# Rotary parts for eight heads at once through DRAM, and three score banks shared with turned maxima

### Which function is being tuned?

```python
kv_c = x @ W_kv;  kv_c = kv_c * rsqrt(mean(kv_c**2) + EPS) * g_kv     # rank 32
q_c = x @ W_q                                                          # rank 64
k = concat([heads(kv_c @ W_kdec, 8), apply_rope(heads(x   @ W_krope, 32))])
q = concat([heads(q_c  @ W_qdec, 8), apply_rope(heads(q_c @ W_qrope, 32))])
# apply_rope(x) = x * cos + concat([-x2, x1]) * sin, with x1, x2 the halves of the 32 features
out = softmax(causal(q @ k.T / sqrt(40))) @ heads(kv_c @ W_vdec, 8)
x = x + out @ W_o
```

### What does the change do?

Rotary products are made for two units (eight heads) at a time. The weights are ordered by halves, so that the 128 columns of one product hold the first (or second) halves of eight heads. Each product is multiplied with both cosine and sine on VectorE, and GpSimd makes the two rotated halves by a subtraction and an addition. The four parts (high and low of two halves) are stored to a DRAM tensor `rope`, and two large DMAs per unit and side bring them to the `stack`, in place of twelve small copies. The content parts are stored once and read twice. In PSUM, the bank of the turned maxima joins the banks for maxima (three instead of two), and the turned maxima take places in the ring of the three score banks. Products, sums and transfers get new places in the order of the slots.

```diff
+TURNS = {(0, 2): (2, False), (0, 5): (3, False), (2, 2): (4, False), (3, 2): (5, False), (4, 4): (6, False),
+         (6, 0): (7, False), (6, 4): (0, True), (7, 2): (1, True)}
+AHEAD = 2
...
+    scores, turns, e = {}, {}, 0
+    for s in range(ITEMS):
+        c, j = s // HG, s % HG
+        for k in range(SLOTS):
+            for kt in SCORES[c][k]:
+                scores[before(c, j) + kt], e = e, e + 1
+            if (s, k) in TURNS:
+                turns[TURNS[s, k][0]], e = e, e + 1
+    return scores, turns, e
...
+PAIRS = UNITS // 2
+GROUPS = 4 * PAIRS
+
+
+
+PRODUCTS = [{(0, 3): (0, 0), (1, 1): (0, 1), (2, 0): (1, 0), (2, 4): (1, 1), (5, 5): (2, 0), (6, 3): (2, 1)},
+            {(0, 2): (3, 0), (0, 5): (3, 1)}]
+TURNED = [{(0, 3): (0, 0, 0), (0, 5): (0, 0, 1), (1, 1): (0, 1, 0), (1, 3): (0, 1, 1),
+           (2, 0): (1, 0, 0), (2, 2): (1, 0, 1), (2, 4): (1, 1, 0), (3, 0): (1, 1, 1),
+           (5, 5): (2, 0, 0), (6, 1): (2, 0, 1), (6, 3): (2, 1, 0), (6, 5): (2, 1, 1)},
+          {(0, 2): (3, 0, 0), (0, 4): (3, 0, 1), (0, 5): (3, 1, 0), (1, 1): (3, 1, 1)}]
...
+def next_pair(u):
+
+    return u // 2 + 1
...
-    con = nc.dram_tensor("content", (6, DH * H, B * T), F32, kind="Internal").ap()
+    con = nc.dram_tensor("content", (4, DH * H, B * T), F32, kind="Internal").ap()
+    rope = nc.dram_tensor("rope", (2 * PAIRS, 2, 4 * HG * (R // 2), T), F32, kind="Internal").ap()
...
-        rot = [[sb(f"rot_{a}{p}", [P, T], F32R) for p in "hl"] for a in "kq"]
+        rot = sb("rot", [P, 4, T], F32R)
...
-        MX, ST = bank[0:2], bank[2:5]
-        PV, MT, WK = bank[5], bank[6], bank[7]
+        MX, ST = [bank[0], bank[1], bank[6]], [bank[4], bank[2], bank[3]]
+        PV, WK = bank[5], bank[7]
...
+            def store_rope(n, i):
+
+                c, cols = n % NC, slice(CH * (n % NC), CH * (n % NC) + CH)
+                sp.wait_ge(l_ready, 2 * n + 2)
+                sp.dma_start(rope[n // NC, i].rearrange("(x r) t -> r x t", x=4)[:, :, cols],
+                             rotated(n)[64 * i:64 * i + 64, :, cols].bitcast(F32)).then_inc(rope_st[i][c], 16)
+
+            def load_rope(v, a):
+
+                m, i = v // 2, v % 2
+                wait(sp, st_done, PER_UNIT * (v - 1))
+                for c in range(NC):
+                    sp.wait_ge(rope_st[i][c], 16 * (2 * m + (2 if i else a + 1)))
+                rows = rope[2 * m + a, i].rearrange("(e j) t -> e j t", j=HG)
+                both, again = ((0, 2 * R), (R, 0))[a]
+                dst = (ks, qs)[a][v % 2]
+                sp.dma_start(dst[both:both + 2 * R, :, :].bitcast(F32), rows).then_inc(ld_stk[v % 2], 16)
+                sp.dma_start(dst[again:again + R, :, :].bitcast(F32), rows[0:R]).then_inc(ld_stk[v % 2], 16)
...
-            for j in range(HG):
-                load_rotary(0, j, 0)
+            store_rope(0, 0)
+            store_rope(1, 0)
             store_content(0)
+            load_rope(0, 0)
             store_content(1)
-            load_rotary(0, 0, 1)
+            store_rope(2, 0)
+            store_rope(3, 0)
+            load_content(0)
+            load_rope(0, 1)
             load_latents(2)
             load_latents(3)
+            for n in range(4):
+                store_rope(n, 1)
...
+                    if not last and u % 2 == 0:
+                        if s < 2:
+                            sp.wait_ge(st_done, PER_UNIT * u + 4 * s + 1)
+                            load_rope(u + 1, s)
+                        if s == 2:
+                            sp.wait_ge(st_done, PER_UNIT * u + 4 * s + 1)
+                            load_content(u + 1)
+                        if s in (3, 5) and more:
+                            for i in range(2):
+                                store_rope(n + s // 2 - 1, i)
+                    if not last and u % 2 == 1:
+                        if s == 0:
+                            load_rope(u + 1, 0)
+                            for i in range(2):
+                                store_rope(n + 2, i)
+                        if s == 1:
+                            load_content(u + 1)
+                        if s == 2:
+                            for i in range(2):
+                                store_rope(n + 3, i)
+                        if s == 3:
+                            load_rope(u + 1, 1)
...
-            def rotary_sum(v, i):
-
-                pool.wait_ge(wk_free, 8 * v + 2 * i + 2)
-                pool.tensor_tensor(out=t1[:, i % 3, :], in0=t1[:, i % 3, :], in1=t2[:, :],
-                                   op=ALU.add).then_inc(s_ready, 1)
-
-            def rotary_low(v, i):
-
-                a, c = i // 2, i % 2
-                pool.wait_ge(h_ready, 4 * v + i + 1)
-                pool.tensor_tensor(out=rot[a][1][:, CH * c:CH * c + CH], in0=t1[:, i % 3, :],
-                                   in1=rot[a][0][:, CH * c:CH * c + CH].bitcast(F32),
-                                   op=ALU.subtract).then_inc(l_ready, 1)
+            def rotary_sum(n, h):
+
+                o = 2 * n + h
+                pool.wait_ge(wk_free, 4 * n + 3 + h)
+                pool.tensor_tensor(out=t1[:, o % 3, :], in0=t1[:, o % 3, :], in1=t2[:, :],
+                                   op=(ALU.subtract, ALU.add)[h]).then_inc(s_ready, 1)
+
+            def rotary_low(n, h):
+
+                o, cols = 2 * n + h, slice(CH * (n % NC), CH * (n % NC) + CH)
+                pool.wait_ge(h_ready, o + 1)
+                pool.tensor_tensor(out=rotated(n)[:, 2 + h, cols], in0=t1[:, o % 3, :],
+                                   in1=rotated(n)[:, h, cols].bitcast(F32), op=ALU.subtract).then_inc(l_ready, 1)
...
-            def rotate(v, q, src):
-
-                i, k = q // 2, q % 2
-                c = i % 2
-                dst, tab_r = ((t1[:, i % 3, :], cos), (t2[:, :], sin))[k]
-                dve.wait_ge(wk_full, 8 * v + q + 1)
-                if k == 0:
-
-                    wait(dve, l_ready, 4 * v + (0, -2, -1, 1)[i])
+            def rotate(n, h, k, src):
+
+                o, c = 2 * n + k, n % NC
+                dst = t2[:, :] if h else t1[:, o % 3, :]
+                tab_r = (cos, sin)[h ^ k]
+                dve.wait_ge(wk_full, 2 * n + h + 1)
+                if h == 0:
+
+                    wait(dve, l_ready, o - 2)
                 else:
-                    wait(dve, s_ready, 4 * v + i)
+                    wait(dve, s_ready, o)
...
-            def project(v, q, dst):
-
-                i, k = q // 2, q % 2
-                a, c = i // 2, i % 2
-                t = slice(T * (v // G) + CH * c, T * (v // G) + CH * c + CH)
+            def project(n, h, dst):
+
+                m, a, c = n // 4, n // 2 % 2, n % 2
+                t = slice(T * (m // 2) + CH * c, T * (m // 2) + CH * c + CH)
                 if a == 0:
-                    mm = pe.matmul(dst[:, :], wkr[:, k, :], xnT[:, t], start=True, stop=True)
+                    mm = pe.matmul(dst[:, :], wkr[:, h, :], xnT[:, t], start=True, stop=True)
                 else:
 
-                    pe.matmul(dst[:, :], wqh[:, k, :], qcT[:, t], start=True, stop=False)
-                    mm = pe.matmul(dst[:, :], wql[:, k, :], qcT[0:RQ, t], start=False, stop=True)
+                    pe.matmul(dst[:, :], wqh[:, h, :], qcT[:, t], start=True, stop=False)
+                    mm = pe.matmul(dst[:, :], wql[:, h, :], qcT[0:RQ, t], start=False, stop=True)
...
-                wait(pe, mrow_ok, 8 * u + m)
-                pe.transpose(MT[0:KT, 0:P], m4[:, j, :], ident[:, :]).then_inc(mt_done, 1)
+                wait_bank(turn_entry(u, m))
+                pe.transpose(ST[turn_entry(u, m) % len(ST)][0:KT, 0:P], m4[:, j, :], ident[:, :]).then_inc(mt_done, 1)
...
+                        if next_pair(u) < PAIRS and (s, k) in PRODUCTS[u % 2]:
+                            g, h = PRODUCTS[u % 2][s, k]
+                            n = 4 * next_pair(u) + g
+                            if (g, h) == (0, 0):
+
+                                pe.wait_ge(ld_wr, 32 * (next_pair(u) + 1))
                                 wait(pe, att_ok, 2 * (u - 1))
-                                if u == G + 1:
-                                    pe.wait_ge(attT_ok, 2)
-                                if u == FREE:
-                                    pe.wait_ge(x2T_ok, 2)
-                            if q == 4:
-                                pe.wait_ge(wql_ok, u + 2)
-                            if (u, q) == (FREE, 1):
-                                pe.wait_ge(route, 2)
-                            if (u, q) == (FREE, 6):
-                                pe.wait_ge(route, 18)
-                            pe.wait_ge(wk_free, 8 * (u + 1) + q)
-                            project(u + 1, q, WK)
+                            if (g, h) == (2, 0):
+                                pe.wait_ge(wql_ok, next_pair(u) + 1)
+                                wait(pe, att_ok, 2 * u)
+                            if u == G + 1:
```

(114 more changed lines are left out.)

116 lines of the change are left out of this document (53 added, 63 removed).

### What did one profiled run look like?

One profiled execution on the slowest core, in us unless ns is written; L12 is line 12 of the kernel. 1 busy time (PEld: TensorE's weight loads), 2 busy tenths in 40 slices (PEclk: granted clock), 3 DMA queues, 4 the chain that ended last, 5 costly groups with the idle time before them and its releaser, 6 DMA issues.

```text
span 583.0 us, 10164 instructions
## 1 busy us (share of the span) xinstructions
PE 512.4 (88%) x2770; PEld 312.0 (54%) x2770; DVE 379.9 (65%) x1083; ACT 305.7 (52%) x755; POOL 251.6 (43%) x428
## 2 busy tenths in 40 slices
PE   1999789899899899999798699899888868999991
PEld 1556344445445445545445363453442758999990
DVE  7351678678688578778478557887842346555652
ACT  2723146736737636737634743475672444666650
POOL 7343046345255245354245114556620016777441
PEclk9975589999999899999999988999978779999996
DMA  5059925817707807618606520468251001153113
GB/s 170 19 133 293 310 58 136 206 23 173 191 6 172 196 2 179 139 22 193 155 10 153 128 53 3 109 138 327 59 152 40 1 15 37 57 157 123 51 52 121
DMA packets 43446, 66.52 MB, mean 114 GB/s; under 512 B 14912, under 2 KB 27456, under 8 KB 43168
## 3 DMA queue, kind: packets, MB, share of 16 engines
q1 hardware_dynamic: 40384, 60.59, 40.2%
q0 software_dynamic: 2496, 5.15, 2.7%
q10 hardware_dynamic: 512, 0.13, 0.1%
HBM read 26.10 MB, written 16.99 MB: 74 GB/s over the span
## 4 chain that ended last, share of the span: by engine, by line
PE 63%; DVE 14%; DMA 7%; issue 6%; SPq 4%; ACT 4%; POOL 1%; ACTq 0%; DVEq 0%; POOLq 0%
PE bank L1407 12%; PE bank L1442 11%; PE bank L1428 9%; PE bank L1335 5%; PE bank L1647 5%; DVE m L1016 4%; DMA stack<-mrow 3%; DVE bank L1021 3%; PE bank L1639 3%; SPq L443 2%; PE bank L1339 2%; ACT probs L791 2%; PE bank L1626 1%; DMA stack<-content 1%; PE bank L1632 1%
## 5 line engine op out<-in xcount | busy, mean ns | idle before, releaser
L791 ACT ACTIVATE probs<-bank 128x512 f32<-128x512 f32 (+3 forms) x384 | 171.6, 491 | 144.8 <-PE bank L1428 142.3
L1407 PE MATMUL bank<-stack 120*128 120x512 f32 (+2 forms) x384 | 152.3, 406 | 16.7 <-DVE m L1021 8.1
L1428 PE MATMUL bank<-stack 121*128 121x512 f32 (+2 forms) x384 | 153.0, 429 | 7.5 <-DMA stack<-mrow 4.7
L680 POOL TENSOR_SCALAR_AFFINE_SELECT probs<-probs 128x128 f32<-128x128 f32 x256 | 73.6, 300 | 142.7 <-ACT probs L791 140.3
L1407 PEld LDWEIGHTS bank<-stack 120*128 120x128 f32 x384 | 74.9, 196 | 100.7 <-DVE m L1021 40.3
L1016 DVE TENSOR_REDUCE m<-bank 128x1 f32<-128x512 f32 x128 | 88.0, 688 | 20.6 <-PE bank L1407 19.9
L1428 PEld LDWEIGHTS bank<-stack 121*128 121x128 f32 x384 | 72.1, 196 | 53.6 <-ACT probs L791 31.3
L1021 DVE CUSTOM_DVE_ANT_0 bank<-bank,mask 128x128 f32<-128x128 f32 (+3 forms) x128 | 62.4, 506 | 34.7 <-PE bank L1407 33.9
L1442 PE MATMUL bank<-probs,vals 128*9 128x512 f32 (+3 forms) x768 | 83.7, 515 | 0.1
L1021 DVE CUSTOM_DVE_ANT_0 bank<-bank,mask,m 128x128 f32<-128x128 f32 (+3 forms) x128 | 71.0, 555 | 14.8 <-PE bank L1407 6.3
L1261 DVE TENSOR_TENSOR hid<-bank,sg 128x352 f32<-128x352 f32 x46 | 24.1, 523 | 34.9 <-ACT sg L908 33.2
(11 more groups left out here) (173 smaller groups left out, 725.5 us busy)
## 6 DMA issues: line engine op xcount, KB each, us to landing
stack<-rot_kh SPq DMA_DIRECT2D x64, 128.0 KB, 2.4
stack<-rot_qh SPq DMA_DIRECT2D x64, 128.0 KB, 2.4
stack<-content SPq DMA_DIRECT2D x16, 384.0 KB
stack<-rot_kl SPq DMA_DIRECT2D x32, 128.0 KB, 2.4
content<-probs SPq DMA_DIRECT2D x8, 512.0 KB, 5.4
stack<-rot_ql SPq DMA_DIRECT2D x32, 128.0 KB, 2.5
gu_in<-gate_up SPq DMA_DIRECT2D x8, 352.0 KB, 6.0
slot_x<-empty SPq DMA_DIRECT2D x4, 520.0 KB, 4.4
```

What stands on the lines that cost most here:

```text
L680: pool.affine_select(out=tri_p, in_=tri_p, compare_op=ALU.is_ge, fill=0.0, base=0, pattern=[[1, P]], channel_multiplier=-1).then_inc(maske ...
L791: act.activation(probs[c][:, j, p_off(c, kt):p_off(c, kt) + width], ST[(before(c, j) + kt) % len(ST)][:, at:at + width], ACT.Exp, scale=SC ...
L1407: pe.matmul(MX[n % len(MX)][:, 0:width], qs[p][0:QK, j, q0:q0 + P], ks[p][0:QK, j, k0:k0 + width], start=True, stop=True).then_inc(mx_done, 1)
L1428: pe.matmul(ST[n % len(ST)][:, 0:width], ks[p][0:QK + 1, j, P * kt:P * kt + P], qs[p][0:QK + 1, j, q0:q0 + width], start=True, stop=True). ...
```

### What were the times without the change?

| | before |
|---|---|
| time, median of 3 (lowest to highest) | 585.29 us (579.42 to 586.14) |
| profiled execution: its time, its span | 584.87 us, 583.0 us |
| TensorE busy | 512.4 us (88%) |
| VectorE, ScalarE, GpSimd busy | 379.9, 305.7, 251.6 us |
| mean granted clock of TensorE | 0.918 |
| DMA moved | 66.52 MB in 43446 packets |
| chain that ended last | PE 63%, DVE 14%, DMA 7%, issue 6%, SPq 4%, ACT 4% |

### What did the forecast say?

The prediction took TensorE to bound the attention loop, with VectorE close behind. It summed 585 - 28 (products) - 5 (third bank) + 2 (VectorE) + 8 (start) + 1 (rows of maxima) = 563 us, range 547 to 579.

### Did it help?

Run time went up by 10.4%.

The changed kernel took 640.81 us (637.12 to 642.31, 4 runs) beside 583.88 us (579.42 to 586.14, 4 runs) for the kernel before: ratio 1.1038, 95% interval 1.0982 to 1.1094. It is slower by a tenth; the ratio is formed from the fast runs, and the quotient of the two medians is 1.0975. The profiled execution had a span of 635.2 us, 52.2 us more than the 583.0 us of before.

What follows compares the result with a forecast made beforehand.

Steps and rivals of the forecast that it cites:

- Sixteen key and sixteen query products fewer save 28 us on TensorE's path, less 2 us for VectorE: Attention loop: 24 products instead of 56 save 33 us of TensorE time, 28 us on the path; busier VectorE returns 2.
- The 39 us from which VectorE was judged: Attention loop: VectorE, busy 35 of 45 us before, was expected to rise towards 35 of 39 us, giving back 2 us.
- The third bank for maxima gives back 5 us: Attention loop: a third bank for maxima should recover about half of TensorE's 10.2 us of waits for them, 5 us.
- The larger transfers delay the rows of maxima by 1 us in all: Attention loop: larger transfers may delay the rows of maxima, which cost 4.7 us before, by 1 us more.
- The start becomes 8 us longer: Before the first maxima: longer GpSimd chain and DRAM round trip, less saved sync queue issues, counted as 8 us longer.
- My two named reasons: Start: sixteen GpSimd operations instead of eight, 10 us more; rotary rows through DRAM, 2 MB of stores costing 8 us.
- The way to a slower kernel that the prediction named: Start grows by 10 + 15 us, bursts delay rows of maxima 28 us, ending about 605 us; slower by over 2%: 0.07.

### Why was the prediction wrong?

The prediction was 563 us, faster by 22 us; the kernel took 640.8 us, slower by 57 us. The main cause is in the transfers. In the loop, 2 KB rows of maxima, without which an item's scores cannot start, came up to 12 us after their issue because bulk transfers had the DMA engines full. With the loop's rotary transfers left out and the content loads and the banks put back, the loop took 341.2 us instead of 378.4 us: these three parts cost 37 us, more than the fewer products gave. Undone alone they give 17, 28 and 15 us, together more than 37, so they overlap. The largest, the content rows, is one that the prediction did not speak of: with their stores and loads put back alone the kernel took 607.7 us (ratio 1.040 instead of 1.104). The other large piece is the start, which is 33 us longer.

Point by point:

- *Sixteen key and sixteen query products fewer save 28 us on TensorE's path, less 2 us for VectorE.* The mechanism is right and the size nearly: busy time of the products fell by 32 us, and with the other three parts of the loop undone, so that nothing else delayed the rows of maxima, the loop was 21.8 us shorter than before (363.0 to 341.2 us), where 26 us had been counted. (The 39 us from which VectorE was judged is too short: 33 us off a loop of 364 us make 45 us into about 41.)
- *The third bank for maxima gives back 5 us.* This step failed. The waits for the maxima did fall, from 10.2 to 2.3 us. But the turned maxima now share the ring of score banks, and three of the eight turns come later. With the former banks and slots put back alone, the waits for maxima were back and the kernel took 619.7 us (ratio 1.066), faster than as changed; before the fifth item of a unit, where most waits for rows stand, these fell from 26.7 to 10.3 us. With the former slots alone and the ring kept it took 632.8 us (ratio 1.084), so the slots are the smaller share. Of the ring's share the trace shows 5.6 us, in which scores waited for ScalarE to take turned maxima out of the shared bank; the rest stays open. A wait that I saw was bought off with one that I didn't look for.
- *The larger transfers delay the rows of maxima by 1 us in all.* This step failed as well. I had read 4.7 us of waits over the whole loop and added 1 us; they became 35.6 us. The trace of before already had rows that took 4 to 5 us to land in the chain; that was the sign of how little room they had. Without the loop's rotary transfers the loop fell by 17 us; with the same bytes in pieces of a head the waits for the rows fell from 35.6 to 9.4 us, but the operands of the next unit then came late and the loop stayed at 377.6 us.
- *What was not in the sum at all: the content rows.* In the loop this cost most: 28 us when they alone are put back, and 14.6 us (355.8 to 341.2) when the rotary transfers and the banks are undone already. The same 768 KB per unit moved as before, but in four transfers of 256 and 128 KB, of which two read the same DRAM rows as the other two. With nothing else under way they took 10 us instead of 6. Their 4 KB packets took up to 1.27 us instead of about 335 ns, first with 15 to 16 of them in flight, more than the 12 of before, and in the end with some 8; and a row of maxima issued meanwhile landed after 9.93 us, its packets moving when the content was nearly through. Too few in flight is therefore not all of it. Whether reading the same rows again or the other split of the rows makes the packets slow was not tried.
- *The start becomes 8 us longer.* Right in sign, four times too small: first score at 104.8 instead of 71.4 us. From the traces, the first store of content is issued at 57.7 instead of 41.5 us (16 us); from there to the first chunk for the maxima it takes 34.9 instead of 20.7 us (14 us), with the DMA engines 0.98 busy and TensorE waiting 20.1 us for the first unit's last rotary load; and the first row of maxima goes out behind a load of weights from DRAM that ScalarE waits for until 100.5 us (3 us). My two named reasons are small: without the round trip through DRAM, and so without 2 MB of stores, the first score came 1 us earlier, with GpSimd's sums moved to VectorE 2 us earlier. The doubled chain of engines ahead of the content parts as a whole, and the volume and order of the other transfers behind it, remain; which of them rules was not settled.

The way to a slower kernel that the prediction named (a start longer by 25 us, rows late by 28 us in all) was the right kind: the start grew by 33 us and the waits for rows by 31 us, most of it inside the loop. It got a chance of 0.07, because the costs of transfers were taken from averages over the loop rather than from the few moments at which a small transfer meets a large one.

The single differences of 1 to 2% among the runs (the slots alone, the pieces, the two of the start) are too small to be divided further.

The Trainium skill's page "DMA: Bandwidth & Descriptors" says, in the part on queues, rings and completion order, that an engine takes turns between queues only after a whole packet, of many descriptors. The delay here, about 9 us from issue to the first packet record of a 2 KB row on a queue of its own, is in keeping with that, and shows that a queue of its own does not make a small transfer prompt. The Trainium skill's page "DMA: Bandwidth & Descriptors" also says, in the part on why a DMA increments its semaphore by 16, that the number of engines of a transfer is the largest number up to 16 that divides the slowest dimension of both its sides; for the 24 rows of the former content load that would be 12. The trace agrees, with 12 packets in flight. The 8 rows of the new second load would by that rule have 8 engines; the some 8 packets in flight at the end of the new loads agree too, but no run here isolates what that costs.

### What carries over to other kernels?

When a change makes transfers fewer and larger, look for the smallest transfer that the critical engine waits for, and compare the time it has from issue to use with the time for which the large ones fill the DMA engines; an average DMA share of 0.5 says nothing about that. Price every transfer that the diff touches, also one that seems to be only rearranged: the content rows, the same number of bytes in another split and with some rows read again, cost this loop 28 us. And a bank that removes the visible wait of one stage may take the slack from the next: check how far ahead each hand-over still runs.

### What did the runs show of the hardware?

A packet of 4 KB from DRAM took about 335 ns in one layout of a load and up to 1.27 us in another of as many bytes, which then moved at 109 and 50 GB/s in its two halves instead of 132 GB/s. Behind a stall of TensorE its clock was lower: in the stretch 220 to 224 us of the changed kernel it was busy 1.01 us of 4, and at 224 to 228 us the granted clock was 0.50, its lower level of 1.2 GHz; over the loop it was 0.96 before, 0.91 as changed and 0.98 with all three parts of the loop undone.
